# Table loads on GpSimd's queue, a later place for the second tile's codes, and split attention loads in a two-layer transformer kernel

### What does this kernel compute?

```python
# layer 0: 32 heads of 16, no mask
q, k, v = split(xn @ qkvw + qkvb)
x = x + softmax(q @ k.T / 4) @ v @ ow + ob
      + xn @ W_base.T + b_base + sum_e w_e * (xn @ A_e) @ B_e      # w = sparsemax(router logits), 8 experts, rank 16
# layer 1: 32 heads of 16, causal
x = x + causal_softmax(q @ k.T / 4) @ v @ Wo.T + bo
      + where(norm(xn) > 64, xn @ w8.T, xn @ w4.T) + bias
# w4, w8 (512 x 512): each weight's code is put together from 4 or 8 bit planes
# (qweight), and looked up in that output row's table of 16 or 256 values
w4 = take_along_axis(lut4, codes & 15, axis=1);  w8 = take_along_axis(lut8, codes, axis=1)
```

### What does the change do?

The table loads are issued on GpSimd's queue, after its residual and row load of a chunk. In the first chunk one code plane is done beside each query or key tile instead of two; the codes of the second output tile are done beside the value and output tiles of that chunk and stored after its output stores. Query and key loads of an attention step wait for the last transposed scores of the step that used the stage, and the value load alone for its last value product; the value load has a semaphore of its own, for which the first value product of a step waits.

```diff
-LOADS = SIDES * (len(Q_ROWS) + len(K_ROWS)) + 1
+LOADS = SIDES * (len(Q_ROWS) + len(K_ROWS))
...
-              "rden0 rden1 rden_out0 rden_out1 load0 load1 load2")
+              "rden0 rden1 rden_out0 rden_out1 load0 load1 load2 vload0 vload1 vload2")
...
-            def slot_tables(l, i, s):
-
-                if l == 0 and i:
-                    for p in slot_picks((i - 1) * SLOT_COUNT + s):
-                        r, j = divmod(p, POS)
-                        if j == POS - 1 and r + 2 < KT * POS:
-                            table_load(sp, r + 2)
-
             def chunk_stores(l, i, b, c, last=False):
...
-                    if l == 0 and i == 0 and ot == QKT // 2 - 1:
-                        code_store(0)
-                    if l == 0 and ot == QKT - 1 and i + 1 < KT:
-                        code_store(i + 1)
-                    slot_tables(l, i, ot)
-                if l == 0 and i == 0:
-                    for r in range(2):
-                        table_load(sp, r)
+                if l == 0 and i + 1 < KT:
+                    code_store(i + 1 if i else 0)
                 for t in range(TT):
...
-                    slot_tables(l, i, QKT + t)
                 if last:
 
                     sp.wait_ge(s_ones, ONES[l][1])
                     load(l, 1, 1)
+                    value_load(l, 1, 1)
                 for t in range(TT):
...
-                    slot_tables(l, i, QKT + TT + t)
+                if l == 0 and i == 0:
+                    code_store(1)
...
+            def value_load(l, it, st):
                 src = vp[l][bass.ds(it, 1)].rearrange("o (k p) w -> p (o k) w", p=P)
-                sp.dma_start(vst[l][st], src).then_inc(s, DMA)
+                sp.dma_start(vst[l][st], src).then_inc(A[l][f"vload{st}"], DMA)
...
                     if it + NSTAGE < STEPS:
+                        sp.wait_ge(S["s_ready"], START + 4 * nb * (it + 1))
+                        load(l, it + NSTAGE, it % NSTAGE)
                         sp.wait_ge(S["pv_done"], START + nb * (it + 1))
-                        load(l, it + NSTAGE, it % NSTAGE)
+                        value_load(l, it + NSTAGE, it % NSTAGE)
...
+            def slot_tables(i):
+
+                for g in range((i - 1) * SLOT_COUNT, i * SLOT_COUNT):
+                    for p in slot_picks(g):
+                        r, j = divmod(p, POS)
+                        if j == POS - 1 and r + 2 < KT * POS:
+                            table_load(pool, r + 2)
+
             def front(l):
                 for i in range(CHUNKS):
...
                     residual(l, i)
                     if i + 1 < CHUNKS:
                         row_loads(pool, l, i + 1)
+                    if l == 0 and i == 0:
+                        for r in range(2):
+                            table_load(pool, r)
+                    elif l == 0:
+                        slot_tables(i)
...
-                        if l == 0 and i == 0:
-                            for e in range(2):
-                                code_plane(2 * ot // QKT, 2 * ot % QKT + e, then)
-                        elif l == 0 and i + 1 < KT:
-                            code_plane(i + 1, ot, then)
+                        if l == 0 and i + 1 < KT:
+                            code_plane(i + 1 if i else 0, ot, then)
...
                         slot(QKT + t)
+                        if l == 0 and i == 0:
+                            code_plane(1, t, then)
...
                         slot(QKT + TT + t)
+                        if l == 0 and i == 0:
+                            code_plane(1, TT + t, then)
...
                     else:
                         pe.wait_ge(S["e_done"], START + 4 * (n + 1))
+                    if g == 0:
+                        pe.wait_ge(S[f"vload{it % NSTAGE}"], START + DMA * (it // NSTAGE + 1))
```

More of the change, by code:

```diff
@@ L376, in program @@
         AN = ("a_ready a_used mm mt mrow mload s_ready e_done p_masked pv_done cx cx_out0 cx_out1 den0 den1 "
-              "rden0 rden1 rden_out0 rden_out1 load0 load1 load2")
+              "rden0 rden1 rden_out0 rden_out1 load0 load1 load2 vload0 vload1 vload2")
         A = [sems(f"a{l}", AN) for l in range(2)]
-        SOFT = ("in", *(f"{n}_in{i}" for n in ("x", "ctx") for i in range(CHUNKS)), "cx_out0", "cx_out1", "den0", "den1", "rden_out0", "rden_out1")
+        SOFT = ("in", "in0", "in1", *(f"{n}_in{i}" for n in ("x", "ctx") for i in range(CHUNKS)), "cx_out0", "cx_out1", "den0", "den1", "rden_out0", "rden_out1")
         counted = [s for group in (D, *F, *A) for n, s in group.items() if n not in SOFT]
@@ L525, in front_stores @@
                 load(l, 0, 0)
+                value_load(l, 0, 0)
                 for c in range(NCH):
@@ L543, in attention_loads @@
                 load(l, 2, 2)
+                value_load(l, 2, 2)
                 for it in range(STEPS - 1):
@@ L887, in one_hot @@
             def one_hot(r):
-                dve.wait_ge(D["in"][r % 2], START + 3 * DMA * (r // 2 + 1))
+                dve.wait_ge(D["in"][r % 2], 3 * DMA * (r // 2 + 1))
                 if r == 0:
@@ L1263, in pick @@
                 if j == 0:
-                    pe.wait_ge(D["in"][r % 2], START + 3 * DMA * (r // 2 + 1))
+                    pe.wait_ge(D["in"][r % 2], 3 * DMA * (r // 2 + 1))
                     pe.wait_ge(D["oh"], START + r + 1)
```

### What did one profiled run look like?

The page is one execution under the profiler, slowest core; times in us unless marked ns, Lnnn a source line. Parts: engine busy times, 40 slices in busy tenths (PEclk is TensorE's granted clock), DMA queues, the critical chain, the costliest instruction groups (busy, mean ns, idle before and its releaser), DMA issues.

```text
span 2205.6 us, 27530 instructions
## 1 busy us (share of the span) xinstructions
PE 2036.8 (92%) x10480; PEld 845.1 (38%) x10480; DVE 1321.7 (60%) x1709; ACT 994.4 (45%) x2041; POOL 413.7 (19%) x672
## 2 busy tenths in 40 slices
PE   4599979999999999999999999899999999989995
PEld 3243424333333333333333444343354444444432
DVE  3545363658999999999961322224366776776611
ACT  1000010105878878788785110111056666665730
POOL 2010100001111111121121210100023343343520
PEclk9899989998999999999998999999978999988998
DMA  5435753543343353244321424422444554464314
GB/s 185 131 107 160 148 152 105 134 108 85 66 66 48 50 82 48 46 90 79 68 67 38 150 96 129 100 100 84 93 67 65 90 75 73 77 112 88 84 61 156
DMA packets 152691, 207.55 MB, mean 94 GB/s; under 512 B 23536, under 2 KB 96240, under 8 KB 150512
## 3 DMA queue, kind: packets, MB, share of 16 engines
q1 hardware_dynamic: 125504, 162.21, 33.5%
q0 software_dynamic: 23552, 38.32, 6.9%
q10 hardware_dynamic: 3504, 5.27, 0.6%
HBM read 131.25 MB, written 73.40 MB: 93 GB/s over the span
## 4 chain that ended last, share of the span: by engine, by line
PE 76%; DMA 11%; DVE 5%; SPq 4%; issue 2%; ACT 2%; POOL 0%; ACTq 0%; DVEq 0%; POOLq 0%
PE pair L1225 22%; PE bank L1540 17%; PE pair L1484 15%; PE bank L1524 10%; PE bank L1225 8%; DMA arena<-v_ones 4%; SPq L512 3%; DMA wqkv<-v_ones 2%; DMA q_parts<-arena 2%; PE pair L1231 2%; PE pair L1367 1%; DMA v_ones<-arena 1%; PE bank L1240 1%; DVE arena L1075 1%; DVE arena L987 1%
## 5 line engine op out<-in xcount | busy, mean ns | idle before, releaser
L1142 DVE TENSOR_REDUCE mx<-pair 128x2 f32<-128x1024 f32 (+3 forms) x840 | 900.0, 1107 | 198.9 <-PE pair L1231 125.6
L850 ACT ACTIVATE arena<-bank 128x512 f32<-128x512 f32 (+3 forms) x1196 | 594.1, 564 | 246.9 <-PE bank L1524 244.0
L850 ACT ACTIVATE prx<-bank 128x512 f32<-128x512 f32 (+2 forms) x596 | 292.8, 547 | 134.0 <-PE bank L1524 133.4
L1524 PE MATMUL bank<-qst_first,kst_first 50*128 50x512 f32 (+3 forms) x672 | 257.9, 466 | 6.8 <-ACT arena L850 3.8
L1225 PE MATMUL pair<-arena,wqkv 128*128 128x512 f32 x512 | 251.6, 632 | 10.8 <-DVE arena L1075 8.8
L642 POOL DMA_DIRECT2D ctx<-cx x256 | 125.4, 496 | 585.9 <-ACT cx L733 585.2
L1540 PE MATMUL bank<-arena 128*32 128x512 f32 (+3 forms) x1632 | 217.2, 606 | 0.0
L1524 PE MATMUL bank<-qst_third,kst_third 50*128 50x512 f32 (+3 forms) x560 | 211.8, 453 | 2.7 <-ACT arena L850 2.1
L1524 PE MATMUL bank<-qst_second,kst_second 50*128 50x512 f32 (+3 forms) x560 | 210.4, 446 | 0.4 <-DMA qst_second<-mrow 0.3
L1484 PE MATMUL pair<-kst_second,qst_second 48*128 48x512 f32 (+3 forms) x560 | 194.5, 460 | 15.2 <-DMA wqkv<-v_ones 9.7
L808 ACT ACTIVATE arena<-pair,bqk 128x512 fp32r<-128x512 f32 x64 | 44.0, 688 | 353.7 <-PE pair L1225 306.3
(11 more groups left out here) (146 smaller groups left out, 2079.0 us busy)
## 6 DMA issues: line engine op xcount, KB each, us to landing
q_parts<-arena SPq DMA_DIRECT2D x32, 512.0 KB, 3.0
k_parts<-arena SPq DMA_DIRECT2D x32, 512.0 KB, 2.8
v_ones<-arena SPq DMA_DIRECT2D x32, 512.0 KB, 3.2
arena<-v_ones SPq DMA_DIRECT2D x22, 512.0 KB, 10.2
qst_first<-q_parts SPq DMA_DIRECT2D x72, 128.0 KB, 4.5
kst_first<-k_parts SPq DMA_DIRECT2D x72, 128.0 KB, 7.4
wo<-code_halves SPq DMA_DIRECT2D x8, 1024.0 KB
prx<-code_halves SPq DMA_DIRECT2D x8, 1024.0 KB
```

The costliest lines, as they stand in the source:

```text
L850: act.activation(o, banks[score_place(l, 4 * n + k) % B_RING][:, off:], ACT.Exp, scale=SCALE)\
L1142: dve.reduce_max(mx[:, it % 2, half, 2 * side:2 * side + 2, qt:qt + 1], pair[n % 2][:, :, 0:w], AX)\
L1524: pe.matmul(banks[i % B_RING][:, off:], kst[l][st][r:r + BROWS, j, kt * P:(kt + 1) * P], qst[l][st][r:r + BROWS, j, qh * CHUNK + off:(qh + ...
```

### How fast was the old version?

| | |
|---|---|
| time, median of 3 runs | 2197.38 us (2196.19 to 2201.18) |
| the profiled execution's own time | 2207.29 us, span 2205.6 us |
| PE (TensorE matmul) busy | 2036.8 us, 92% |
| DVE (VectorE) busy | 1321.7 us, 60% |
| ACT (ScalarE) busy | 994.4 us, 45% |
| POOL (GpSimd) busy | 413.7 us, 19% |
| first layer's front and attention | 0 to 515 and 515 to 1210 us |
| second layer's front and attention | 1210 to 1580 and 1580 to 2103 us |

### Did it help?

The kernel now needs 3.1% less time.

The changed kernel took 2127.57 us (median of 4 runs, 2126.32 to 2132.92) against 2197.14 us before (4 runs, 2196.19 to 2201.18). The ratio is 0.9685, 95% interval 0.9664 to 0.9705. Timed again beside the last experiments it took 2134.62 us against 2193.07 us, 0.9739 (0.9694 to 0.9784). Medians are of all runs, while ratios leave out runs more than 1.5% above the fastest of their kernel, among them three executions of the kernel before that took 2956.0, 6097.0 and 7456.9 us, so the two can give slightly different gains.

What follows compares the result with a forecast made beforehand. The prediction took TensorE to bound both stages when nothing holds it up. Its terms, 18 + 4 + 22 + 26 = 70 us, took 2197.4 to 2127 us, between 2100 and 2165, with chance 0.93 of faster.

Steps and rivals of the forecast that it cites:

- The value store behind the tables: First layer's first chunk: first value store issued behind two 1 MB table loads; 18 us off TensorE's 20.8 us wait.
- The moved codes: First layer's first chunk: half of the code planes moved out of the query and key tiles; no gain of its own.
- The whole front: First layer's front: 18 us for the value-store wait and 4 us for the table look-ups.
- The late table: Later chunks of the first front: 9.3 us of "issue" before table look-ups read as a late table; 4 us gained.
- The load waits: Second layer's attention: TensorE waits 24.2 us in 13 places for a step's loads; 22 us gained.
- the waits for the score maxima: Second attention, strongest way to the other side: VectorE's maxima replace load waits; near 2210 us with table stalls; slower 0.03.
- The clock behind the waits: Second layer's attention: load waits lower the granted clock to 0.87 against 0.99, worth some 60 us; 26 us taken.
- The loads' part: Second layer's attention: 22 us for the load waits and 26 us for the clock.

Runs made afterwards that it cites:

- the front's part alone: Changed kernel with attention loads as before: queries, keys and values in one go after the last value product, one semaphore; 2150.57 us, ratio 0.984.
- the loads' part alone: Kernel before with only the attention-load part of the diff; 2155.37 us, ratio 0.9884.

### Why was the prediction right in its total, and which terms were not?

The main cause of the measured 69.6 us is two waits of TensorE that were for a DMA, and the clock that fell behind them. In the first front TensorE no longer waits 20.8 us for a value eviction that stood behind a store issued after 2 MB of tables. In the second attention it no longer waits 24.2 us in 13 places for step loads, and its stretch there is 55.6 us shorter in the traces. The rest of the front's part comes of VectorE's moved code planes. With the front's part alone the kernel took 2150.6 us and with the loads' part alone 2155.4 us, against 2175.5 us for the kernel before beside them; with the whole front and either half of the load change, 2125.

1. **The value store behind the tables, forecast at 18 us.** The wait was named rightly, the cause of it only in part. The prediction held the common queue to be what delays the store, and put the tables' share of the DMA engines at 3 us. With the tables put back on SyncE's queue, ahead of the first value store, a wait of 20.6 us came back and the kernel took 2148.7 us against 2134.6. But that moves the tables in time as well as in queue. In the changed kernel the first value store is issued 1.6 us ahead of the first table and lands in 3.3 us. The third is issued behind both tables, on the other queue, and lands as late as the first one did behind them on its own queue. The issues of value stores in three short windows, the changed kernel's first and third store and the first of the kernel before (count, KB, us from issue to landing):

```profile
v_ones<-arena SPq DMA_DIRECT2D x1, 512.0 KB, 3.3
```

```profile
v_ones<-arena SPq DMA_DIRECT2D x1, 512.0 KB, 19.5
```

```profile
v_ones<-arena SPq DMA_DIRECT2D x1, 512.0 KB, 19.4
```

So, as an estimate from these lines, sharing the DMA engines with the tables costs a store some 16 us, not 3, on either queue; what frees TensorE is that the first two value stores now go out ahead of the tables. The late stores behind them cost TensorE only 3.4 us, at an output store that took 14.4 us to land. A kernel with the tables on SyncE's queue, but behind the value stores, was not run. The Trainium skill, DMA: Bandwidth & Descriptors, in the section Issuing engines are not separate DMA queues, says that DMAs started by different engines run on the same 16 engines and interleave, and that issuing from several saves only the time to initiate, which is usually small. The traces agree, with 19.5 us behind the tables on another queue and 19.4 on the same.

2. **The moved codes, not priced at all.** The prediction named them and gave them no term of their own. VectorE did two code planes beside each query or key tile, and the timeline of before shows TensorE waiting for it, 3.54 us before the last of those tiles; with one plane per tile the value products start at 68.86 us instead of 76.92. With the codes put back the ratio was 0.9823 against 0.9739 for the whole change, some 18 us of 2190; the two intervals overlap. Part of that is again the tables: with the codes ready sooner they were issued ahead of the last key stores, one of which took 14.0 us to land where 2.8 was the median, and TensorE waited 8.0 us behind it. The start of the first attention in the traces divides the front best:

| front | start of the first attention, us |
|---|---|
| as before, two executions | 499.4, 492.5 |
| tables back on SyncE's queue | 486.4 |
| codes back | 479.1 |
| whole change, six executions | 462.7 to 472.7, median 468.2 |

The whole front is worth about 28 us by this table, against 22 forecast (18 and 4); the place of the tables about 18, that of the codes about 11, each from one execution and with 10 us between executions of the same front. The timed runs have 14 us for the tables and 18 for the codes, so which of the two is larger is not settled.

3. **The late table, forecast at 4 us: wrong.** The 9.3 us of "issue" before the look-ups of the later chunks were read as tables that come late, and with the tables on the other queue 8.7 us were left. TensorE waited for the one-hot codes of VectorE, VectorE stood behind an eviction that waited for ScalarE, and ScalarE waited for a query store to free its buffer. The chain behind the longest of these waits, in the changed kernel:

```profile
255.06 0.69 ACT L814 ACTIVATE arena<-pair,bqk 128x512 fp32r<-128x512 f32 x1 [10.92 <-DMA q_parts<-arena]
255.79 0.75 DVE L1081 SCALAR_TENSOR_TENSOR arena<-pair,bqk,arena 128x512 fp32r<-128x512 f32 x1 [8.29 <-ACT arena L814]
...
259.02 1.28 DVE L900 TENSOR_SCALAR rbp<-prx,cst 128x2048 f32<-128x2048 bf16 x1
...
260.40 2.04 PE L1232 MATMUL bank<-rbp,cx 128*128 128x512 f32 x2 [7.21 <-issue]
```

The waits of ScalarE for query stores in the first front hardly moved, from 16.7 us in 3 places before to 17.5 in 3 after.

4. **The load waits, forecast at 22 of 24.2 us.** All 24.2 us went, and the waits for the score maxima did not take their place (9.8 us before, 10.2 after). The prediction gave two reasons, queries and keys sooner and values apart. Each alone is enough: 2125.3 us with the value load on its own semaphore and nothing sooner, 2125.1 us with the sooner loads and one semaphore.

5. **The clock behind the waits, forecast at 26 us.** The mechanism was right. In the traces the second attention, from the first scores of its third stage to the last scores of its first, took 449.6 us before and 394.0 after, 55.6 us less, of which 24.2 were waits; the rest, 31 us, went with the clock that rose from 0.90 to 0.99. Another reading, that the causal products keep the clock low, is out: it is 1.00 over 28 us of the changed kernel's second attention, and when loads were made late in the first attention, which has no causal product, 45.9 us of waits came with 19 us more of busy matmuls and a clock of 0.94. The Trainium skill, TensorE: Matmul & The Clock Gate, in the section on HAM oscillation, describes a loop whose DMA waits of about 3 to 5 us send the engine back to half clock step after step, so that the next products start cold. The trace of before shows the same after shorter waits: the 1.05 us of idle in three that the prediction named had 0.85 us in the three before them, and the clock was 0.50 (1.2 GHz) for the nine us that followed. The 28 us of the changed kernel's second attention at full clock:

```profile
1823.00:1851.00 28.00, 27.32 (x259) 13.09 (x257) 22.91 (x30) 21.17 (x52) 12.33 (x23) 1.00 0.60 94
```

6. **The total, 2127 forecast and 2127.6 measured, is nearer than its terms, and partly by luck.** The loads' part was forecast at 48 us and measured at 20 to 25 in timed runs (2175.5 to 2155.4 without the front's part, 2150.6 to 2125.3 with it). The traces say why. The stretch of the second attention took 394.0 to 402.3 us in eight executions without load waits. With such waits it took 449.6 us in the trace that the forecast was read from, and 421.1 in the kernel with the front's part alone, which has the same loads. The runs in which the kernel before was first timed, 2196 to 2201 us, had lost nearly as much; in other runs it took down to 2164 us. One set spread over 32.5 us while its clock fell from 0.958 to 0.939, and 0.019 of 2190 us is, as an estimate, 42 us of full clock, enough for all of it. The changed kernel, in the same set, spread over 15 us at 0.961 to 0.956. Part of the gain is thus the removal of a loss whose size differs from run to run, and the size of the whole lies between 50 and 70 us by what the kernel before happened to lose. What decides how long the clock stays low behind a wait is open.

### What carries over to other kernels?

A DMA wait of one or two microseconds on TensorE can cost more than its length, here 1.4 to 2.3 times (65 us for 45.9 of waits, 55.6 for 24.2), if the granted clock is 0.5 after it: compare the clock of the stage with a stage that has no waits before pricing it. Read a kernel with such waits from several runs, as one execution can be 20 to 30 us off its other runs. When a wait is put down to "issue", follow the engines behind it one by one before a cause is named, and price each part of a change by itself, the moved work of the helping engine too. When a store is late behind large loads, look at which was issued first before moving either to another queue: behind 2 MB of tables it took 19 to 20 us on the same queue and on another.

### What did the runs show of the hardware?

**A wait does not always cost clock, and a longer one not always more.** In the kernel with late loads in the first attention, two waits for loads stand 48 us apart (windows of 3 us):

```profile
642.00:645.00 3.00, 1.38 (x12) 0.30 (x4) 2.58 (x4) 1.73 (x4) 0.00 (x0) 1.00 1.05 137
645.00:648.00 3.00, 0.74 (x4) 0.30 (x4) 0.00 (x0) 0.10 (x1) 0.00 (x0) 0.92 1.08 209
648.00:651.00 3.00, 3.00 (x14) 0.70 (x12) 1.23 (x1) 1.07 (x3) 0.00 (x0) 0.51 0.15 39
...
690.00:693.00 3.00, 0.96 (x8) 0.30 (x4) 2.15 (x3) 1.30 (x3) 0.00 (x0) 1.00 1.06 175
693.00:696.00 3.00, 2.74 (x18) 1.03 (x18) 1.54 (x2) 1.63 (x4) 0.00 (x0) 1.00 0.52 139
```

After 3.9 us of idle in two windows the clock fell to 0.51 for some 3 us; after 2.3 us it stayed at 1.00. In the kernel before, 1.9 us of idle in two windows (1882 to 1888) were followed by nine us at 0.50:

```profile
1882.00:1885.00 3.00, 2.15 (x14) 0.62 (x13) 2.74 (x3) 2.45 (x5) 0.00 (x0) 1.00 1.09 249
...
1894.00:1897.00 3.00, 3.00 (x24) 1.19 (x20) 1.56 (x2) 1.53 (x4) 0.64 (x1) 0.50 0.05 11
1897.00:1900.00 3.00, 3.00 (x38) 1.89 (x35) 1.02 (x2) 1.31 (x6) 0.64 (x1) 0.85 0.00 0
```

**VectorE slows beside GpSimd's residual.** In the changed kernel VectorE's code planes meet GpSimd's additions (105.70 to 111.8 us). The same instruction on 128x512 takes 0.43 us ahead of them and 1.38 us beside them:

```profile
103.67 0.43 DVE L995 TENSOR_SCALAR arena<-arena 128x512 int32<-128x512 int32 x1
...
105.70 6.07 POOL L594 TENSOR_TENSOR arena<-arena,rb 128x512 f32<-128x512 f32 x4 [24.32 <-DVE arena L1118]
106.18 1.38 DVE L995 TENSOR_SCALAR arena<-arena 128x512 int32<-128x512 int32 x1
107.59 1.64 DVE L998 TENSOR_TENSOR arena<-arena 128x512 int32<-128x512 int32 x1
```

The Trainium skill, SBUF — State Buffer, in the section SBUF: two separate sides, says that the two engines share one pair of ports, held for a whole instruction by whichever starts first. The trace agrees as to the conflict: 0.43 to 1.38 us, and 0.69 to 1.64 us for the two-input instruction. No time of the kernel hangs on it here, as TensorE was busy with its router products.
